# Two transfers of a one-core transformer kernel moved: the clearing of spare rows, and the store of the output

**Profiler page.** How to read it: one execution, slowest core, us unless ns; L and a number is a source line. 1 busy time by engine, 2 the same in 40 slices (tenths; PEclk the granted TensorE clock), 3 DMA queues, 4 the chain that set the end, 5 groups by cost and what they waited for, 6 DMA issues and landing times. The chain is left out here.

```text
span 1783.5 us, 32350 instructions
## 1 busy us (share of the span) xinstructions
PE 1283.3 (72%) x10064; PEld 834.2 (47%) x10064; DVE 994.2 (56%) x3542; ACT 817.8 (46%) x2139; POOL 510.4 (29%) x793
## 2 busy tenths in 40 slices
PE   3999768888477299999995888857715665944394
PEld 2666434445244166666662444434413444922283
DVE  2666556775532476776774766653235855248522
ACT  2455335554232376666661555523225523734264
POOL 1111121111376101111113111127731323724474
PEclk9999959997698699999996899959967866967587
DMA  5000030000111410000000000011120001100012
GB/s 192 12 12 12 21 119 7 6 6 0 43 52 42 139 35 3 3 3 6 3 1 9 8 6 6 3 33 48 48 59 1 2 1 37 52 28 0 24 49 68
DMA packets 54653, 53.59 MB, mean 30 GB/s; under 512 B 7833, under 2 KB 46241, under 8 KB 54561
## 3 DMA queue, kind: packets, MB, share of 16 engines
q1 hardware_dynamic: 46624, 36.18, 6.6%
q0 software_dynamic: 7936, 16.27, 3.1%
HBM read 30.34 MB, written 15.93 MB: 26 GB/s over the span
## 5 line engine op out<-in xcount | busy, mean ns | idle before, releaser
L459 POOL DMA_INDIRECT e_xg<-rows_x,e_p_index x124 | 121.6, 981 | 115.9 <-DVE e_p_index L425 79.4
L1133 ACT ACTIVATE lt_wts<-lt_psum_keys 128x768 f32<-128x768 f32 x128 | 104.2, 814 | 93.7 <-PE lt_psum_keys L972 93.7
L465 POOL DMA_INDIRECT rows_y<-e_yb,e_p_index x124 | 122.1, 985 | 73.6 <-issue 30.2
L1430 PE MATMUL e_psum_bank<-e_W,e_tT 128*128 x156 | 93.1, 680 | 43.6 <-ACT e_tT L1482 41.0
L1532 DVE TENSOR_TENSOR e_hid<-e_silu,e_psum_bank 128x256 f32<-128x256 f32 x78 | 32.9, 421 | 152.2 <-ACT e_silu L1492 152.2
L1248 DVE TENSOR_REDUCE lt_mx<-lt_psum_rows 128x2 f32<-128x256 f32 x136 | 57.3, 421 | 106.2 <-PE lt_psum_rows L972 106.0
L1857 ACT ACTIVATE at_wts<-at_masked,at_nmax 128x128 f32<-128x128 f32 (+1 forms) x256 | 112.7, 449 | 0.4 <-DVE at_nmax L1937 0.4
L1945 DVE COPY at_wtsT<-at_psum_turned 128x384 f32<-128x384 f32 x128 | 65.4, 552 | 69.1 <-PE at_psum_turned L1699 69.1
L1848 ACT ACTIVATE at_sizes<-at_psum_bank 128x384 f32<-128x384 f32 x128 | 55.8, 488 | 91.6 <-PE at_psum_bank L1664 91.2
L1249 DVE TENSOR_REDUCE lt_mx<-lt_psum_rows 128x2 f32<-128x512 f32 x136 | 92.5, 680 | 0.0
L1498 ACT COPY e_yb<-e_psum_bank 128x128 f32<-128x128 f32 x78 | 20.7, 265 | 141.1 <-PE e_psum_bank L1447 141.1
(11 more groups left out here) (443 smaller groups left out, 3603.6 us busy)
## 6 DMA issues: line engine op xcount, KB each, us to landing
e_y<-rows_y SPq DMA_DIRECT2D x24, 256.0 KB, 4.1
lt_xin<-tokens SPq DMA_DIRECT2D x20, 128.0 KB, 2.0
rows_x<-tokens SPq DMA_DIRECT2D x1, 2496.0 KB, 14.3
e_W<-in_L_ffn_w SPq DMA_DIRECT2D x2, 1024.0 KB, 7.2
rows_x<-e_tn SPq DMA_DIRECT2D x8, 256.0 KB, 2.3
e_W<-in_L_ffn_W SPq DMA_DIRECT2D x1, 2048.0 KB
rows_x<-e_xn SPq DMA_DIRECT2D x8, 256.0 KB, 2.3
e_xg<-rows_x,e_p_index POOLq DMA_INDIRECT x124, 2.5
```

The costliest lines, as they stand in the source:

```text
L459: self.nc.gpsimd.indirect_dma_start(self.xg[b % SLOTS][:], None, self.m.rows_x, at)\
L465: self.nc.gpsimd.indirect_dma_start(self.m.rows_y[0:self.places.K * ROWS_X, :], at, self.yb[b % STORES][:], None)\
L1133: nc.scalar.activation(wts[:, n % 4, :, :], key_unit[:, :, 0:3 * P], ACT.Exp, scale=float(DL) ** -0.5).then_inc(key_free.sem, 1)
L1430: nc.tensor.matmul(ps_h[b % 2][:], tT[b % 2][:], w13[:, bass.ds(expert[b] * 2, 2 * F0)], start=True, stop=True)\
```

**Timings so far.**

| what | before |
|---|---|
| time, median of 3 runs | 1788.86 us (1785.36 to 1795.4) |
| time of the profiled execution | 1785.33 us |
| span of its trace | 1783.5 us |
| mean granted TensorE clock, share of full speed | 0.854 |
| TensorE matmul busy | 1283.3 us (72%) |
| VectorE busy | 994.2 us (56%) |
| ScalarE busy | 817.8 us (46%) |
| GpSimd busy | 510.4 us (29%) |

**Task.**

```python
x = L0_attn_a_x
x = x + linear_attention(layernorm(x))      # first stage
x = x + latent_and_experts_top2(layernorm(x))
x = x + attention(layernorm(x))
x = x + latent_and_experts_top2(layernorm(x))
x = x + state_space(layernorm(x))
x = x + experts_top1(layernorm(x))
x = x + window_attention(layernorm(x))
x = x + experts_top1(layernorm(x))          # last stage; x is the output

def experts_top1(x, Wr, br, ln_g, ln_b, W1, b1, W2, b2):
    xt = x.reshape(-1, x.shape[-1])
    router_probs = softmax(xt @ Wr + br)
    gates = max(router_probs, axis=-1, keepdims=True)
    onehot = one_hot(argmax(router_probs, axis=-1), E)
    xn = layernorm(xt) * ln_g + ln_b
    h = relu(einsum('te,td,edf->tf', onehot, xn, W1) + b1[idx])
    y = (einsum('te,tf,efd->td', onehot, h, W2) + b2[idx]) * gates
    return y.reshape(x.shape)
```

**Change tried.** The spare rows are cleared in the linear attention block, by a DMA of ScalarE's queue whose source is a new tile of zeros of 128 columns, and nothing waits for it before the first top-2 expert stage. `load_and_normalize` no longer issues it or waits for it. The last expert stage is given the output: SyncE stores each group of four tiles when VectorE has added it, and the statistics, the scales and the normalization of that stage are left out. A copy of one column per group on VectorE marks the group as written, in every stage of this kind. The block that stored the output is gone.

```diff
--- before.py
+++ after.py
@@ -497,21 +497,17 @@
         var, rstd = sb("var", [P, NT]), sb("rstd", [P, NT])
         exponent = sb("exponent", [P, NT])
         var_ready, rstd_ready = scope.raised("var_ready"), scope.raised("rstd_ready")
-        rows_cleared = scope.raised("rows_cleared", 16)
         block = scope.engines()
 
         @block.sync
         def _(sp):
             for name in ("tokens", "linear attention"):
                 m.loads[name].start(sp)
-            sp.wait_ge(m.constants, 1)
-            spare = m.rows_x[NT * P:, :].rearrange("(b p) d -> p b d", p=P)
-            sp.dma_start(spare, m.XN_behind[:, 0:1, :].to_broadcast([P, most_blocks(2), D])).then_inc(rows_cleared.sem, 16)
-            sp.wait_ge(*rows_cleared(0, 16))
 
         @block.gpsimd
         def _(pool):
             nc.gpsimd.memset(m.minus_half[:], -0.5)
+            nc.gpsimd.memset(m.zero[:], 0.0)
             nc.gpsimd.memset(exponent[:], -0.5)
             nc.gpsimd.memset(m.eps[:], EPS)
             nc.gpsimd.memset(m.minus_one[:], -1.0)
@@ -706,6 +702,8 @@
         @block.scalar
         def _(act):
             prime(act, proj_free, act_free)
+            spare = m.rows_x[NT * P:, :].rearrange("(b p) d -> p b d", p=P)
+            act.dma_start(spare, m.zero[:].unsqueeze(1).to_broadcast([P, most_blocks(2), D])).then_inc(m.rows_cleared, 16)
             act.wait_ge(*cleared(0))
             act.wait_ge(*WvT_done(0))
             for n in range(2):
@@ -1366,6 +1364,7 @@
 
         @block.sync
         def _(sp):
+            sp.wait_ge(m.rows_cleared, 16)
             exchange.store_x(sp, tn, tn_ready)
             exchange.all_stored(sp)
             for g in range(NGROUP):
@@ -2395,7 +2394,7 @@
                 steps.restart(dve)
 
 
-def experts_top1(nc, m, name):
+def experts_top1(nc, m, name, out=None):
 
 
 
@@ -2414,6 +2413,7 @@
         var, rstd, away, shift = (sb(f"ln_{n}", [P, NT]) for n in ("var", "rstd", "away", "shift"))
         xn = sb("xn", [P, NT, D])
         xT = [sb(f"xT{n}", [D, GROUP * P]) for n in range(2)]
+        written = sb("written", [P, NGROUP])
         lg, diff, ex = (sb(n, [P, NT, E]) for n in ("lg", "diff", "ex"))
         equal, key = sb("equal", [P, NT, E]), sb("key", [P, NT, E])
         most, best, total, gate = (sb(n, [P, NT]) for n in ("most", "best", "total", "gate"))
@@ -2436,6 +2436,7 @@
         hT_ready, y_done = sem("hT_ready"), sem("y_done")
         hT_high_ready = sem("hT_high_ready")
         y_loaded = [sem(f"y_loaded{g}", 16) for g in range(NGROUP)]
+        out_stored = sem("out_stored", 16)
         block = scope.engines()
 
         @block.sync
@@ -2448,6 +2449,13 @@
                 sp.dma_start(y[:, own, :], tokens[:, own, :]).then_inc(y_loaded[g].sem, 16)
             for g in range(NGROUP):
                 sp.wait_ge(*y_loaded[g](0, 16))
+            if out is not None:
+                for g in range(NGROUP):
+                    own = slice(g * GROUP, (g + 1) * GROUP)
+                    sp.wait_ge(*fin.x_ready(g))
+                    sp.dma_start(out.rearrange("b (t p) d -> p (b t) d", p=P)[:, own, :], m.X[:, own, :])\
+                      .then_inc(out_stored.sem, 16)
+                sp.wait_ge(*out_stored(NGROUP - 1, 16))
 
         @block.gpsimd
         def _(pool):
@@ -2460,8 +2468,9 @@
             pool.wait_ge(*done)
             nc.gpsimd.tensor_tensor(shift[:], away[:], rstd[:], ALU.mult).then_inc(ln_scales.sem, 1)
             exchange.run(pool)
-            for g in range(NGROUP):
-                fin.scales(nc, pool, m, g)
+            if out is None:
+                for g in range(NGROUP):
+                    fin.scales(nc, pool, m, g)
 
         @block.tensor
         def _(pe):
@@ -2588,8 +2597,9 @@
                     if n >= STORES:
                         act.wait_ge(*exchange.stored(n - STORES))
                     nc.scalar.copy(exchange.yb[n % STORES][:], ps_y[n % 2][:, 0:D]).then_inc(exchange.y_ready.sem, 1)
-            for g in range(NGROUP):
-                fin.normalize(nc, act, m.XN, m.X, g)
+            if out is None:
+                for g in range(NGROUP):
+                    fin.normalize(nc, act, m.XN, m.X, g)
 
         @block.vector
         def _(dve):
@@ -2640,7 +2650,9 @@
                     done = steps.done(nc.vector.scalar_tensor_tensor(m.X[:, t, :], y[:, t, :], gate[:, t:t + 1], m.X[:, t, :],
                                                                      ALU.mult, ALU.add))
                 dve.wait_ge(*done)
-                fin.statistics(nc, dve, m.X, g)
+                nc.vector.tensor_copy(written[:, g:g + 1], m.eps[:, 0:1]).then_inc(fin.x_ready.sem, 1)
+                if out is None:
+                    fin.statistics(nc, dve, m.X, g)
 
 
 def window_attention(nc, m, name):
@@ -2886,19 +2898,6 @@
             sp.dma_start(dst, src).then_inc(self.sem, 16)
 
 
-def store(nc, m, out):
-
-    with ExitStack() as ctx:
-        stored = ctx.enter_context(nc.semaphore("stored"))
-        block = ctx.enter_context(nc.Block())
-        clear_behind(block)
-
-        @block.sync
-        def _(sp):
-            sp.dma_start(out.rearrange("b (t p) d -> p (b t) d", p=P), m.X[:, 0:NT, :]).then_inc(stored, 16)
-            sp.wait_ge(stored, 16)
-
-
 def program(nc, a, out):
 
     m = Model()
@@ -2915,7 +2914,9 @@
         m.minus_half = sb("minus_half", [P, NT])
         m.eps = sb("eps", [P, NT])
         m.minus_one = sb("minus_one", [P, NT])
+        m.zero = sb("zero", [P, D])
         m.constants = ctx.enter_context(nc.semaphore("constants"))
+        m.rows_cleared = ctx.enter_context(nc.semaphore("rows_cleared"))
         cols, rows = sb("cols", [P, N_COLS]), sb("rows", [P, N_ROWS])
         consts = sb("consts", [P, N_CONSTS])
         col = lambda n: cols[:, COLS[n][0]:COLS[n][0] + COLS[n][1]]
@@ -3003,12 +3004,11 @@
             [lambda: state_space(nc, m, "ss")],
             [lambda: experts_top1(nc, m, "e11")],
             [lambda: window_attention(nc, m, "wa")],
-            [lambda: experts_top1(nc, m, "e12")],
+            [lambda: experts_top1(nc, m, "e12", out)],
         ]
         for block in blocks:
             for part in block:
                 part()
-        store(nc, m, out)
```

**After the run.** Run time went down by 1.0%.

The changed kernel takes 1769.62 us, the median of 12 runs (1762.38 to 1773.97), against 1788.21 us for the kernel before (12 runs, 1776.67 to 1795.4). The ratio is 0.9899 with a 95% interval of 0.9878 to 0.9919: 18 us faster, with some 14 to 22 us inside the interval. The profiled execution has a span of 1764.9 us and a mean granted TensorE clock of 0.86.

A forecast was written before the change was run, and what follows sets the result against it. The prediction took single waits at the program's two ends, with no engine near its peak, to set the time there. 4.6 - 0.5 + 12.3 = 16.4 us off 1788.86 us gave 1772.5 us, between 1764 and 1781 us.

The forecast's parts named there:

- The next stage starts at 19.7 us when the first block no longer waits for the clearing: 4.6 us: Program start: without the clearing wait the barrier follows VectorE, next stage near 19.7 us instead of 24.30 us, 4.6 us gained.
- 0.5 us lost to the clearing beside the first fetch: Linear attention's start: the clearing transfer shares the DMA engines with the first fetch, an estimated charge of 0.5 us.
- Additions of about 1.25 us a group, 5.0 us in all: Last stage's end: four VectorE groups of about 1.25 us, mark included, start at 1762.87 us and end near 1767.9 us.
- The last store lands 2.3 us behind its issue, the earlier ones run beside the additions, and the close takes 0.8 us: Program end: 256 KB stores land in 2.3 us, three beside additions; last lands near 1770.4 us, plus 0.8 us close.
- 12.3 us gained at the end, by the tail of statistics, scales and normalization, a barrier ahead of the store, and most of the store: Program end: dropping that tail, the barrier before 1777.71 us and most of the 1 MB store gains 12.3 us.
- the forecast end (1771.2 us): Program end: span predicted to end at 1771.2 us, where it ended at 1783.5 us.
- The strongest way to no gain: the granted clock falls otherwise over the middle: 1283 us of matmuls: moved loop start loses 1% of the 0.854 clock, time stays 1785 us; within 0.5% had chance 0.12.
- the prediction's own price, 13 us for 1%: Over the 1283 us of matmuls, losing 1% of the granted clock would cost some 13 us.
- The forecast of 16.4 us: Whole kernel: predicted total gain, 4.6 - 0.5 + 12.3 = 16.4 us, from 1788.86 us to about 1772.5 us.

**Why the prediction was right in its sum, and where its steps were off.**

The main cause of the measured gain of 18 us is the work that the last stage did for a next stage that does not exist. In the profiles the tail, from the last stage's first addition to the end, fell from 20.63 to 8.60 us, 12.0 us. With the statistics chain (VectorE's statistics, GpSimd's scales, ScalarE's normalization) left out and the store still in a block of its own, the tail took 10.8 us: 9.8 us go by leaving out the chain alone. Storing by groups in the same block took the tail from there to 8.6 us, another 2.2 us. In the other order, with the stores by groups and the chain kept, it took 15.1 us: 5.5 us for the stores and then 6.5 us for the chain, as 3.3 us go by either. The second cause is the start, where the next stage begins 4.7 us earlier since the first block no longer waits for the clearing transfer. With the start alone changed the kernel took 0.9965 of the time before (0.9946 to 0.9983), with the end alone 0.9927 (0.9906 to 0.9948), with both 0.9899 (0.9878 to 0.9919), where the product of the two is 0.9892.

Point by point:

- *The next stage starts at 19.7 us when the first block no longer waits for the clearing: 4.6 us.* It started at 19.61 us, 0.26 us behind VectorE, a gain of 4.69 us. The clearing transfer landed at 23.86 us before, and the stage began 0.44 us behind that; with a landing out of the way, the next limit was VectorE's end at 19.26 us, and the subtraction gave the answer.
- *0.5 us lost to the clearing beside the first fetch (a charge that no row gave).* Nothing was lost: the first projection starts at 30.32 us, 4.69 us earlier than before, the whole gain. The fetch took a little longer to reach TensorE (21.94 - 19.61 = 2.33 us against 2.10 us), but TensorE's next products wait for ScalarE's copy of the first weights, and ScalarE comes to that only at 22.98 us, behind a table load that ends at 22.96 us. The products start at 24.10 us, so the fetch had slack. When the clearing was issued by SyncE in the first block, ahead of the fetch, the data came 2.4 us later still, and the projection moved by only 0.9 us. By the Trainium skill's page "DMA: Bandwidth & Descriptors", section "Issuing engines are not separate DMA queues", transfers issued by different engines run on the same 16 DMA engines and interleave. The trace agrees with it: the stage's second fetch, issued by SyncE at 20.23 us, landed 6.0 us later, where the later ones of its kind took 2.0 us, and ScalarE's clearing was in flight until 33.9 us. The clearing took 14.1 us in the new place and 14.3 us in the old one, so ScalarE's queue did not make it cheaper; what the move bought is that the first fetch did not stand behind 2.5 MB.
- *Additions of about 1.25 us a group, 5.0 us in all.* Right: 1756.30 us to 1761.32 us, 5.02 us.
- *The last store lands 2.3 us behind its issue, the earlier ones run beside the additions, and the close takes 0.8 us.* Half right. SyncE first waits for all four loads of the scattered results, 3.6 us, so that the first store is issued at 1759.45 us, 1.8 us after its group was written; the four then follow each other closely and land 3.0 us behind their issue (median, 2.4 to 3.2 us), not 2.3 us. With the statistics kept, the stores were some 2 us apart and landed in 2.3 us. The 0.8 us for the close had no row; SyncE waited 0.2 us at the barrier behind the last landing. From the last mark to the end it took 3.6 us, where the prediction had 3.3 us: the landing was mis-sized one way and the close the other, and that the sum came out so near is in part luck. The Trainium skill's page "DMA: Bandwidth & Descriptors", section "Anatomy of one DMA — SWDGE (gpsimd) path", puts a transfer at 2.0 us plus its bytes over 436 GB/s, which for the 256 KB of a store is 2.6 us, an estimate; the page has it for transfers that GpSimd issues, and these are SyncE's. The stores of normalized rows in this kernel took 2.3 us and these four 3.0 us, on either side of it.
- *12.3 us gained at the end, by the tail of statistics, scales and normalization, a barrier ahead of the store, and most of the store.* The sum was right, at 12.0 us, but the list of what costs was not. The barrier itself costs 0.3 us where VectorE ends last. ScalarE's normalization costs nothing: with it and without it the tail was 15.1 us. And the largest single item was not on the list: 4.1 us between GpSimd's last operation and the end of the block. The subtraction of the forecast end (1771.2 us) from the measured one (1783.5 us) took it in without naming it, so that the sum was right for a reason which the prediction did not know. A later forecast of only one half of the end, the store left in its own block without the chain, missed for that reason: 13.2 us forecast for that tail, 10.8 us measured.
- *The strongest way to no gain: the granted clock falls otherwise over the middle.* It did not come. The middle, from the first fetch of linear attention to the last stage's first addition, was 1738.57 us before and 1736.69 us after, and over eight profiles it lay between 1733.0 and 1743.7 us in no relation to the change. The mean granted clocks of the two profiled executions were 0.854 and 0.860 of full speed. By the prediction's own price, 13 us for 1%, this difference would be worth some 9 us, and the middle gave 1.9 us: the price was not borne out.

The forecast of 16.4 us is nearly 2 us short of the measured 18 us; of the 2.2 us between it and the 18.6 us between the two profiles, 0.6 us belong to the start, -0.3 us to the end, and 1.9 us to the middle, where they lie within its scatter. One place of it can be seen: in linear attention's first turn eight matmuls took 6.66 us in the profile of before and 5.39 us in the one after. The kernel with the start alone changed has the same start and had the longer turn again: linear attention's first addition came 21.0 us behind the first fetch, against 19.9 us in the changed kernel and 21.1 us before.

The account of the 12 us, from the times of four kernels (us from the first addition's start; a store counts as issued when its issue ends):

| | last addition ends | last store issued | end |
|---|---|---|---|
| before | 7.8 | 15.2 | 20.6 |
| statistics kept, stored by groups | 8.0 | 8.5 | 15.1 |
| no statistics, store in its own block | 4.8 | 5.7 | 10.8 |
| changed | 4.8 | 5.5 | 8.6 |

From the first line to the third, 2.9 us go by VectorE's statistics no longer standing between the additions, and 6.6 us by the store no longer waiting for the last group's statistics, scales and GpSimd's 4.1 us; the remaining 0.3 us of the 9.8 us lie behind the issue of the store, where SyncE's wait for the landing is 4.7 us in both and its wait at the last barrier is 0.5 us in the one and 0.2 us in the other. From the third to the fourth, the store's last quarter replaces the whole of it at the end. The second line shows why moving the store alone is worth 5.5 us and not more: its data are in place at 10.4 us, and the block waits 4.4 us longer for GpSimd.

**What to carry to other kernels.**

Look at both ends of a program for work and waits that serve no one: the last of a row of like stages prepares a next stage that isn't there, and a first block may wait for a transfer whose reader comes hundreds of microseconds later. Such gains are read as differences of two times in the trace, and they hold whatever the middle does; the whole time of one run, which scatters by ten microseconds here, can't show them. When a block ends later than the last instruction that the profile shows, measure the gap behind each engine's last operation in several kernels before naming the one that causes it: here the gap behind ScalarE was 2.4 us and looked like its own, and stayed when its work was left out. And when two parts of a change shorten the same tail, take each out alone: what a part is worth depended here on the order, 9.8 or 6.5 us for the chain and 5.5 or 2.2 us for the stores.

**What the runs showed of the hardware that was not expected.**

GpSimd seems to reach the end of a block late where it has issued many indirect transfers. Behind the last top-1 expert block, with 46 of them, the next block's first event (or the end of the span, where no block follows) comes 4.1 us behind GpSimd's last operation, in four kernels, whether or not ScalarE works after it. Behind the other top-1 block of the kernel before, also with 46, it is 1584.28 - 1580.19 = 4.1 us. In the same kernel the gap is 607.90 - 601.21 = 6.7 us behind the first top-2 block, which issues 78, and 218.76 - 218.44 = 0.3 us behind linear attention, which issues none. The rows of the kernel before for the last two:

```profile
217.83 0.61 POOL L219 TENSOR_TENSOR tokens<-la_xh,la_rstd 128x256 f32 x1 [0.19 <-POOL la_xh L216]
218.76 0.50 SPq L860 DMA_DIRECT2D lt_xin<-tokens  x1
...
601.01 0.20 POOL L267 TENSOR_TENSOR e_f_shift<-e_f_away,e_f_rstd 128x4 f32<-128x4 f32 x1
601.25 1.65 ACT L274 ACTIVATE tokens<-tokens,e_f_shift,e_f_rstd 128x128 f32<-128x128 f32 x4 [1.75 <-POOL e_f_shift L267]
607.90 0.52 SPq L170 DMA_DIRECT2D at_xin<-tokens  x1
```

That is 0.09 us for each indirect transfer in both kinds of expert block. That it goes by their number is read from three kinds of block, which differ in their other work too, and was not tried by changing the number; what GpSimd does in that time the trace does not show. Where GpSimd's last work is the scatter, as in the changed kernel's last stage, the barrier waits for the additions and not for GpSimd: with the store in its own block and no statistics it came 0.28 us behind VectorE and 9.4 us behind the end of GpSimd's last scatter, so this closing costs nothing there. By the Trainium skill's page "Perfetto Trace Analysis", section "GPSIMD Engine Instruction", an instruction's span on GpSimd in a hardware profile is to be treated as unreliable; the gaps here are taken to the next block's first event on other engines or to the end of the span, but they start at such an end, and the 0.20 us of the last operation would change them little.
